# Tiles numbered as they fill, two experts to a tile, and dense first results

### Which function is being tuned?

```python
def _moe(x, Wr, br, W1, b1, W2, b2):        # E = 8 experts, H = 512, TOP_K = 2
    logits = xt @ Wr + br
    top_vals, top_idx = jax.lax.top_k(logits, TOP_K)
    mask = jnp.zeros_like(logits, dtype=bool).at[jnp.arange(xt.shape[0])[:, None], top_idx].set(True)
    gate = jax.nn.softmax(jnp.where(mask, logits, -jnp.inf), axis=-1)
    h = jax.nn.relu(jnp.einsum('td,edh->teh', xt, W1) + b1)
    y = jnp.einsum('teh,ehd->ted', h, W2) + b2
    out = jnp.einsum('ted,te->td', y, gate)

x = x + 0.5 * ffn(layernorm(x))
x = x + attention(layernorm(x))             # 16 heads of 8; window of 16 each way, and token 0 global
x = x + 0.5 * ffn(layernorm(x))
```

### Which lines change?

Routing of the first mixture goes in four groups of eight 128-row blocks instead of eight groups of four. The weights are scaled and split by ScalarE, VectorE and GpSimd instead of by products on TensorE. A tile is a pair of 128-row halves, each with an expert of its own, and there are 36 tiles. Tiles are numbered in four phases, one after each group: a phase can be loaded when its group is scattered and its table stands, whatever later groups are still being scattered; the tables of phases 1 to 3 are worked out between tiles 0 to 8. The up products are made for each half (24 of 128 columns instead of 12 of 256), and TensorE reads its two expert numbers for every tile. Results of the first mixture are stored in the order of the tiles (`expert_rows`), unscaled, by plain transfers; GpSimd works out where each row's results lie, gathers them with four indirect transfers ahead of the norms of each attention step, and VectorE applies the gates as it adds them. The loops of tiles and of attention steps are unrolled.

```diff
-    TILES = B * S * TOPK // SLOT_T + E - 1
-    REGION = B * S + SLOT_T
+    HALVES_FULL = B * S * TOPK // P
+    TILES = (HALVES_FULL + E) // SH
+    HALVES = SH * TILES
+    SPARE = HALVES - HALVES_FULL
+    REGION = B * S + P
+    XROWS = E * REGION + SPARE * P
...
-    W = (2 * NT_B, NT_B)
+    W = (4 * NT_B, NT_B)
     UNITS = (NT // W[0], NT // W[1])
     BASE = (0, UNITS[0])
-    RING = 4
+    PHASES = (tuple((W[0] * TOPK * (g + 1) - E + 1) // SH for g in range(UNITS[0] - 1)) + (TILES,), (TILES,))
+    N_PHASES = UNITS[0]
+    PAD_AT, TABLE_AT, REACHED_AT = 12, {0: 1, 4: 2, 8: 3}, 30
+    RING = NT // (W[0] * TOPK)
...
-            for i in range(-2, 3):
+            for i in range(-2, B + 2):
                 some(i)
-            with eng.Fori(0, (B - 5) // 2) as pair:
-                step(3 + pair * 2, 0, True, True, True, True, True)
-                step(4 + pair * 2, 1, True, True, True, True, True)
-            for i in range(3 + (B - 5) // 2 * 2, B + 2):
-                some(i)
 
...
+        def tiles(step):
+
+            for t in range(TILES):
+                step(t, t % 2, TILES - 1 - t)
...
+            def load(ffn, t, row):
+                rows_at, width = rows_in(ffn)
+                for h in range(SH):
+                    sp.dma_start(xg[:, t % 2, h, 0:width], rows_at[bass.ds(row[h], P), :]).then_inc(loaded[t % 2], 16)
+
+            def rows_of(t):
+                return rows(tab_row[0:1, SH * t:SH * t + SH], SH, XROWS - P)
+
+            def store_rows(t):
+                sp.wait_ge(y_done, t + 1)
+                for h in range(SH):
+                    sp.dma_start(y1[(SH * t + h) * P:(SH * t + h + 1) * P, :], ysb[:, t % 2, h, :]
+                                 ).then_inc(rows_stored[t % 2], 16)
...
+            def phase_ready(ffn, t):
+                for p, (first, top) in enumerate(zip((0,) + PHASES[ffn], PHASES[ffn])):
+                    if t == first:
+                        sp.wait_ge(table_done, tables_by(ffn, p))
+                        if ffn == 0:
+                            sp.wait_ge(group_scattered[p], 16 * TOPK * W[0])
+                        else:
+                            for u in range(2):
+                                sp.wait_ge(scattered[u], scattered_by(UNITS[1] + u, u))
+                        if top == TILES:
+                            sp.wait_ge(padded, 16 * E * (ffn + 1))
+
+            def next_load(ffn, t):
+                if t < TILES:
+                    if ffn == 1 and t == 0:
+                        sp.wait_ge(ends_done, 2)
+                        pad(sp, 1)
+                    phase_ready(ffn, t)
+                    if t >= 2:
+                        sp.wait_ge(gh_done, ffn * TILES + t - 1)
+                    load(ffn, t, rows_of(t))
+
+            for t in range(AHEAD):
+                next_load(0, t)
+            for t in range(TILES):
+                if t == PAD_AT:
+                    sp.wait_ge(ends_done, 1)
+                    pad(sp, 0)
+                next_load(0, t + AHEAD)
+                store_rows(t)
+            for t in range(TILES):
+                next_load(1, t)
...
+            def less_last_row():
+                pool.wait_ge(w1_loaded, 16 * 3)
+                for e in range(E):
+                    nc.gpsimd.tensor_tensor(w1f[0:D - 1, e, :], w1f[0:D - 1, e, :], w1_last[0:D - 1, e, :], ALU.subtract
+                                            ).then_inc(w1_less, 1)
...
             def attention_step(i, odd, fetch, project, middle, finish, route):
 
+                if fetch:
+                    gather(i + 2, par(i, odd))
                 if project or route:
...
             def scatter(ffn, m, u):
 
-                n = BASE[ffn] + m
-                wait_ahead_of_dma(tagged, n + 1, 0, n)
+                if ffn == 0:
+                    pool.wait_ge(ln_done, m + 1)
+                    pool.wait_ge(slot_done, m + 1)
+                else:
+                    pool.wait_ge(tagged, m + 1)
                 for t in range(W[ffn]):
                     for k in range(TOPK):
+                        to, width = rows_in(ffn)
+                        n = m * W[ffn] + t
                         pool.indirect_dma_start(
-                            xs, bass.IndirectOffsetOnAxis(ap=slot_i[:, u, k, t:t + 1], axis=0),
-                            xn[:, place_of(ffn, m, u, t), k, :], None).then_inc(scattered[u], 16)
-
-            def scatter_beat(k, u):
-                if there(k - 2):
-                    scatter(0, k - 2, u)
+                            to, bass.IndirectOffsetOnAxis(ap=slot_i[:, k, n:n + 1], axis=0),
+                            row_of(ffn, m, u, t, k)[:, 0:width], None
+                        ).then_inc(scattered[u] if ffn else group_scattered[m], 16)
+
+            def gather(m, u):
+
+                wait_some(pool, added, m - 1)
+                for k in range(TOPK):
+                    for t in range(UT):
+                        n = m * UT + t
+                        pool.indirect_dma_start(yg[:, u, k, t, :], None, y1,
+                                                bass.IndirectOffsetOnAxis(ap=y_at_i[:, k, n:n + 1], axis=0)
+                                                ).then_inc(fetched[u], 16)
...
+            def place_results():
...
+                pool.wait_ge(slot_done, UNITS[0])
+                pool.wait_ge(wl_done, 2 * E)
+                pool.wait_ge(table_done, N_PHASES)
...
+                pool.wait_ge(reached_done, 1)
+                link(nc.gpsimd.tensor_tensor(moved[:, 1:N_PHASES, :], moved[:, 1:N_PHASES, :], reached[:, :, :], ALU.mult))
+                link(nc.gpsimd.tensor_tensor(y_at[:, 0, :], slot_flat, moved[:, 0, :], ALU.subtract))
+                for p in range(1, N_PHASES):
+                    link(nc.gpsimd.tensor_tensor(y_at[:, 0, :], y_at[:, 0, :], moved[:, p, :], ALU.subtract))
+                link(nc.gpsimd.tensor_copy(y_at_i[:, :, :].rearrange("p k n -> p (k n)"), y_at[:, 0, :]))
...
+            less_last_row()
+            for m in range(UNITS[0]):
+                scatter(0, m, m % 2)
+            place_results()
+            for u in range(2):
+                pool.wait_ge(rows_stored[u], 32 * ((TILES + 1 - u) // 2))
+            batches(pool, attention_step)
+            tiles(tile_step)
...
+            def high_weights(experts):
+                for e in experts:
+                    act.wait_ge(w1_less, e + 1)
+                    nc.scalar.activation(w1h[:, e, :], w1f[:, e, :], ACT.Copy, scale=W1SCALE).then_inc(wh_done, 1)
+                    act.wait_ge(w2_loaded, 16)
+                    nc.scalar.activation(w2h[:, e, :, :], w2f[:, e, :, :], ACT.Copy, scale=W2SCALE).then_inc(wh_done, 1)
...
+            def low_weights(experts):
+                for e in experts:
+                    dve.wait_ge(wh_done, 2 * e + 1)
+                    nc.vector.scalar_tensor_tensor(out=w1l[:, e, :], in0=w1f[:, e, :], scalar=W1SCALE, in1=w1h[:, e, :],
+                                                   op0=ALU.mult, op1=ALU.subtract).then_inc(wl_done, 1)
...
+            def count_tiles(ffn, p):
+
...
+                V = nc.vector
+                whole = p + 1 < len(PHASES[ffn])
+                link(V.tensor_scalar(tops_i[:, :], taken[:, :], 0.0 if whole else P - 1.0, None, ALU.add))
+                link(V.tensor_scalar(tops_i[:, :], tops_i[:, :], -P, None, ALU.bitwise_and))
+                link(V.tensor_copy(tops[:, ffn, p + 1, :], tops_i[:, :]))
...
+                link(V.tensor_tensor(more[:, :], tops[:, ffn, p + 1, :], tops[:, ffn, p, :], ALU.subtract))
+                settle()
...
+                link(V.tensor_tensor(past_w_, past_, run_step[:, None, :].broadcast_to([1, n, E]), ALU.mult))
+                settle()
+                link(V.tensor_reduce(run_add[:, first:HALVES], past_w_, AX.X, ALU.add))
+                settle()
...
+                link(V.tensor_scalar(tab_row[:, first:top], run_i[:, first:top], EB, None, ALU.logical_shift_right))
+                settle()
+                V.tensor_scalar(tab_e[:, first:top], run_i[:, first:top], E - 1, None, ALU.bitwise_and
+                                ).then_inc(table_done, 1)
...
+            def result(ffn, t, u):
+                dve.wait_ge(y_full, ffn * TILES + t + 1)
+                wait_some(dve, stored[u] if ffn else rows_stored[u], (t - u) * 16)
+                if ffn == 0:
+                    nc.vector.tensor_copy(ysb[:, u, :, :], y[u][:, 0:SH * D].rearrange("p (h d) -> p h d", d=D)
+                                          ).then_inc(y_done, 1)
+                    return
+                nc.vector.tensor_copy(y_row[:, u, :], meta[:, t, :, 0])
                 for h in range(SH):
                     last = nc.vector.tensor_scalar(ysb[:, u, h, :], y[u][:, h * D:(h + 1) * D],
-                                                   meta[:, bass.ds(t, 1), h, 1], None, ALU.mult)
+                                                   meta[:, t, h, 1:2], None, ALU.mult)
```

(198 more changed lines are left out.)

514 lines of the change are left out of this document (211 added, 303 removed).

### Where does the old version spend its time?

The page is one execution under the profiler, slowest core; times in us unless marked ns, Lnnn a source line. Parts: engine busy times, 40 slices in busy tenths (PEclk is TensorE's granted clock), DMA queues, the critical chain, the costliest instruction groups (busy, mean ns, idle before and its releaser), DMA issues.

```text
span 852.7 us, 28177 instructions
## 1 busy us (share of the span) xinstructions
PE 615.8 (72%) x9816; PEld 489.9 (57%) x9817; DVE 595.8 (70%) x1985; ACT 323.3 (38%) x831; POOL 426.5 (50%) x722
## 2 busy tenths in 40 slices
PE   2498844999994688887868586788754069999920
PEld 1244313889894466665656365666543059889820
DVE  7535342777774688998969768699985447777744
ACT  1132322545551265444414344344431035545500
POOL 8547770666665123444434425455446226666630
PEclk9999999999998699999969788799986579999975
DMA  9111114233232000000010101000000223233237
GB/s 284 48 32 48 49 57 83 79 87 84 77 88 64 22 15 16 27 28 25 25 29 28 28 2 28 28 27 16 15 14 27 56 62 85 77 87 84 76 115 205
DMA packets 63290, 49.56 MB, mean 58 GB/s; under 512 B 7452, under 2 KB 56604, under 8 KB 63206
## 3 DMA queue, kind: packets, MB, share of 16 engines
q1 hardware_dynamic: 51942, 28.53, 12.7%
q0 software_dynamic: 9088, 18.76, 6.9%
q10 hardware_dynamic: 2176, 1.07, 0.7%
HBM read 25.35 MB, written 22.97 MB: 57 GB/s over the span
## 4 chain that ended last, share of the span: by engine, by line
PE 44%; DVE 26%; issue 11%; ACT 6%; DMA 6%; POOL 5%; SPq 1%; ACTq 0%; DVEq 0%; POOLq 0%
PE psum L1438 4%; PE psum L1458 4%; PE psum L1439 4%; PE psum L1440 4%; PE psum L1457 4%; PE psum L1459 4%; PE psum L1314 4%; DVE krow L918 3%; PE psum L1427 2%; POOL dispatch_rows L610 2%; PE psum L1396 2%; PE psum L1402 2%; PE psum L1397 2%; DVE mx L895 2%; DVE w1f L901 2%
## 5 line engine op out<-in xcount | busy, mean ns | idle before, releaser
L623 POOL DMA_INDIRECT result_rows<-ysb,y_row x156 | 152.9, 980 | 59.0 <-issue 59.0
L610 POOL DMA_INDIRECT dispatch_rows<-xn,slot_i x128 | 125.5, 980 | 43.1 <-issue 43.1
L1106 DVE SCALAR_TENSOR_TENSOR rl<-psum,rh 128x512 f16<-128x512 f32 x156 | 105.1, 692 | 27.1 <-ACT rh L783 27.1
L1459 PE MATMUL psum<-w2h,rl 128*128 x624 | 115.4, 219 | 0.0
L1458 PE MATMUL psum<-w2l,rh 128*128 x624 | 115.4, 219 | 0.0
L1457 PE MATMUL psum<-w2h,rh 128*128 x624 | 115.0, 220 | 0.0
L783 ACT ACTIVATE rh<-psum 128x512 f16<-128x512 f32 x156 | 93.2, 597 | 24.5 <-PE psum L1440 15.4
L602 POOL TENSOR_TENSOR carrier<-ones 128x1 f32<-128x1 f32 x102 | 20.0, 197 | 158.0 <-ACT xn L758 96.7
L1438 PE MATMUL psum<-gh,w1h 128*128 128x256 f16 x312 | 86.8, 278 | 1.9 <-DVE gl L1101 1.1
L1439 PE MATMUL psum<-gl,w1h 128*128 128x256 f16 x312 | 86.7, 278 | 0.0
L1440 PE MATMUL psum<-gh,w1l 128*128 128x256 f16 x312 | 86.6, 278 | 0.0
(11 more groups left out here) (247 smaller groups left out, 1486.0 us busy)
## 6 DMA issues: line engine op xcount, KB each, us to landing
xg<-dispatch_rows SPq DMA_DIRECT2D x78, 130.0 KB
yg<-result_rows SPq DMA_DIRECT2D x32, 128.0 KB
xn<-result_rows SPq DMA_DIRECT2D x32, 128.0 KB, 2.7
result_rows<-ysb,y_row POOLq DMA_INDIRECT x156
xres<-in_L_attn_x_dram SPq DMA_DIRECT2D x4, 512.0 KB, 6.0
w1f<-in_L_ffn_W_dram SPq DMA_DIRECT2D x1, 2048.0 KB, 8.8
dispatch_rows<-xn,slot_i POOLq DMA_INDIRECT x128
out_dram<-xres SPq DMA_DIRECT2D x4, 512.0 KB, 3.5
```

The lines of the kernel that those rows point to most:

```text
L610: pool.indirect_dma_start(xs, bass.IndirectOffsetOnAxis(ap=slot_i[:, u, k, t:t + 1], axis=0), xn[:, place_of(ffn, m, u, t), k, :], None).t ...
L623: pool.indirect_dma_start(ys, bass.IndirectOffsetOnAxis(ap=y_row[:, u, h:h + 1], axis=0), ysb[:, u, h, :], None).then_inc(stored[u], 16)
L1106: nc.vector.scalar_tensor_tensor(out=rl[:, u, 2 * h:2 * h + 2, :].rearrange("p j s -> p (j s)"), in0=z[2 * u + h], scalar=0.0, in1=rh[:, u ...
L1459: last = nc.tensor.matmul(o, rl[:, u, j, a], wh, start=False, stop=(j == HC - 1))
```

### What were the times without the change?

| | |
|---|---|
| time, median of 3 runs | 851.49 us (847.25 to 853.31) |
| the profiled execution's own time | 854.5 us |
| its span | 852.7 us |
| TensorE matmul busy | 615.8 us (72%) |
| VectorE busy | 595.8 us (70%) |
| GpSimd busy | 426.5 us (50%) |
| ScalarE busy | 323.3 us (38%) |
| mean granted clock of TensorE | 0.893 of full |

### Did it help?

New time over old: 1.343, so slower.

The changed kernel takes 1137.28 us (1133.06 to 1138.80) against 849.37 us before; the ratio is 1.343, 95% interval 1.331 to 1.355. The ratio compares fast runs alone and so leaves out one run of the kernel before (853.31 us, over 1.5% above the fastest), which is why it is not the quotient of the two medians. The prediction was 806 us.

The account below looks back on a forecast made before the run. VectorE was taken to set the first tile, TensorE to bound the expert stages, and GpSimd's gathers to lengthen attention steps. The sum was 851.5 - 55 - 7 + 19 = 808 us; forecast 806 us, range 776 to 834 us.

Parts of the forecast that it names:

- a little for two table reads: Expert stages: TensorE's two table reads in each tile add only a little, within about 3.15 us a tile.
- The first tile at 88 us: Start of first expert stage: VectorE's normalisations, four routing groups, one table and low weight halves end at about 88 us.
- 36 tiles at about 3.15 us: First expert stage: 36 tiles end near 202 us, 55 us gained; second expert stage gains 7 us.
- The row at 256.73 us: First expert stage before: last results leave then, giving 118.6 us for 39 tiles, 3.04 us a tile.
- Attention loses about 19 us: Attention: gathers lose 50 us, unrolling returns 35, net about 15 lost, and 4 more for the first gathers.
- the gathers and the first load: Attention: four gathers cost about 4.2 us a step, 50 us over 12 steps; replacing a plain load costs 4 more.
- the 35 us that were read off the loop's turns: Attention: steps take 21.3 us inside a turn, 28.2 across its end; unrolling five turns gives back 35 us.
- The scatters end before the twentieth tile needs them: First expert stage: GpSimd's 64 scatters, about 1.3 us each, end near 125 us, in time for the twentieth tile.
- The way to the other side: Start and tiles: first tile near 120 us (+32), read stalls in 72 tiles (+36), about 876 us; slower chance 0.04.

Follow-up runs that it names:

- all three parts undone: Changed kernel with W1 loads of 128 rows, constant experts without table reads, and plain fetch instead of gathers in attention: 770.57 us, ratio 0.901 to the kernel before.

### Why was the prediction wrong?

The prediction was 806 us, faster than before (its sum gives 808 us); the kernel became 34% slower. The main causes are two, of nearly the same size. The loads of the first expert weights (W1) fill 127 partitions and keep about one of 16 transfer engines busy, which costs 150 us and had no term in the sum. And the own experts of each half load TensorE with register instructions that it cannot hide, which costs 159 us; the sum had "a little for two table reads" there, about 0.1 us a tile. A third cost, 61 us for the gathers in attention, was in the sum with nearly its size.

**The first tile at 88 us.** The prediction built the start from VectorE's work, and that work was sized well: with both W1 loads made 128 partitions wide, and the bias row written over the last partition behind them, the first transposes came at 76.3 us and the first up product at 84.8 us. In the changed kernel they came at 224.3 and 232.7 us, since the sum had no term for loads that the change reshapes from 128 to 127 partitions. Each of the two loads is 2 MB. All engines stood idle from 40 to 180 us, and until the second load was in, the transfers moved 26 GB/s at a share of 0.07, about one engine of 16. The kernel before had its W1 load of 2 MB in 8.8 us. At 128 partitions the new loads ran at 275 GB/s and the kernel took 987.4 us instead of 1137.3. The Trainium skill, page "DMA: Bandwidth & Descriptors", section "Why a DMA increments its semaphore by 16 and not by 1", says that a transfer is spread over the largest number of engines up to 16 that divides the slowest dimension on both sides, and gives 127 partitions as a case for one engine; the trace agrees (0.07 of 16, 26 GB/s).

**36 tiles at about 3.15 us.** A tile took 5.62 us, so the two expert stages became 89 and 78 us longer, where the prediction had them a few us shorter. It priced the products rightly: with constants for the expert numbers and no read of the table the same 52 products took 3.02 us. What failed is "a little for two table reads". The prediction looked at the read and not at the addresses: every expert number in a register asks for register instructions ahead of the products, 34 in a tile against about 19 before, and the up products among them are now 0.056 us apart instead of 0.109 us. They stretched the products of a tile from 2.80 to 4.16 us, about 0.04 us for each instruction, and they left the read in the open: from the transposes to the first up product it was 1.46 us instead of 0.22. Three runs and the records of TensorE's sequencer show that the register instructions are the cause of both. With constants but the read kept, a tile took 3.2 to 3.4 us, so the read itself costs little: it began 0.8 us before the tile's transposes, under products of the tile before. With one register expert for both halves, 17 register instructions and 256 columns, the products ran at full rate, the read began 0.6 us ahead, and a tile took 3.55 us. In the changed kernel it began 0.1 us behind the start of the transposes, so the products waited for it. The profile put that wait, 1.0 us at the head of each tile, on VectorE, which makes the low parts of the rows; it was not that, since VectorE's work was the same in the run with constants, where the wait was gone.

The prediction also read the old stage a little short. The row at 256.73 us, taken for the last results, is an earlier scatter; TensorE's last product ended at 265.6 us, and a tile took 3.09 us (the median spacing of the transposes) instead of 3.04. For the gain of fewer tiles this made next to no difference.

**Attention loses about 19 us.** The mechanism held, and the size was somewhat low: the stretch between the two expert stages grew by 31.5 us. Replacing the four gathers of each step by plain transfers gave 60.6 us back (54 were put on the gathers and the first load), and the stretch is then 392.4 us against 422.6 before, 30 us less, against the 35 us that were read off the loop's turns.

**The scatters end before the twentieth tile needs them.** In the changed kernel the tiles were too slow to test this. With all three parts undone it held: the last scatter went out at 133.4 us instead of near 125, and the tile that needs it, the twenty-first, had its transposes at 166.9 us. But earlier tiles wait for earlier scatters, and these had no term: the load of the fifth tile waited 13.0 us for them, TensorE waited 22.1 us for rows in that stage, and the stage ended at 225.6 us, 40 us earlier than before instead of 55.

**The way to the other side.** The prediction's strongest case against itself, 876 us, named both places, a late first tile and stalls of the table reads, but gave the first another reason (VectorE's routing) and sized them at 32 and 36 us, where 148 and about 159 us were measured. The range of 776 to 834 us had been drawn around the sum as if both were small.

With all three parts undone together the kernel took 770.6 us, 84 us less than before; it uses constant experts and plain rows, so this bounds what is left of the change and is no usable kernel. Its first tile started 62 us earlier than before, its attention was 30 us shorter and its second expert stage 15 us shorter, but its first expert stage was 22 us longer. What the numbering of tiles, the weights off TensorE and the unrolled steps give one by one was not run.

### What carries over to other kernels?

When a change alters the partition count of a large load, work out its bandwidth anew from the first profile: here a DMA share of 0.07 over an idle stretch, about one engine of 16 at work, was the sign. When a tile becomes smaller or gets more addresses of its own, count the register instructions between the products, not only the products: 17, half of them among products of 256 columns, cost next to nothing here, 34 among products of 128 columns did not. And put no transfer on an engine between the scatter that ends its step and the work that the next step waits for.

### What was not expected of the hardware?

Loads of 127 partitions ran at 26 GB/s where the same loads at 128 ran at 275 GB/s. Two register instructions among three products of 128 columns stretched the three from 0.17 to 0.24 us. A read of the table that cost about 0.2 us a tile among products with fixed addresses, where it began 0.8 us ahead of the tile's transposes, cost 1.2 us among these, where it had no lead.
